# Windowed attention on TensorE: values of four heads in four column tiles, scores of a pair of heads as two row tiles, another order of the work

## The edit

The queries lose their zero padding (`qz` becomes `qs`, without the axis of two). Each head of a pair has 48 rows of its own, at row 0 and at row 64, and its products use those rows alone; the row with the negated maximum exists once in each half. The transposed scores of a pair are six products of 128 columns, in place of three of 256, one bank for each head. The values are multiplied for four heads in one go, the four in four column tiles one after another, in place of two heads in two column tiles. The order of the work in `step` is another, and the stacks are not set to zero at the start.

```diff
-ONES_ROW = 112
+HALF = P // 2
+MAX_ROW = 48
...
-        qz = sb("qz", [P, RING, PAIRS, 2, P], F16)
+        qs = sb("qs", [P, RING, PAIRS, P], F16)
...
-        probs = sb("probs", [P, 4, 3, 2, P], F32)
+        probs = sb("probs", [P, 4, 2, 3, P], F32)
...
-        def flat_pt(p):
-
-            return psum[:].rearrange("p b n -> p (b n)")[:, (2 + 2 * (p % 2)) * 512:(2 + 2 * (p % 2)) * 512 + 3 * 2 * P]
+        def scores_t_banks(p):
+
+            return psum[:, 2 + 2 * (p % 2):4 + 2 * (p % 2), 0:3 * P]
...
-                sp.dma_start(ks[ONES_ROW:ONES_ROW + 1, u, :, :],
-                             k.valid_row[:, :, bass.ds(at, 3 * P)]).then_inc(s_stack[u], 16)
+                for a in range(2):
+                    sp.dma_start(ks[a * HALF + MAX_ROW:a * HALF + MAX_ROW + 1, u, :, :],
+                                 k.valid_row[:, :, bass.ds(at, 3 * P)]).then_inc(s_stack[u], 16)
...
-                sp.dma_start(qz[ONES_ROW:ONES_ROW + 1, u, :, :, :].rearrange("o p a t -> o (p a) t"),
-                             mT[:]).then_inc(s_mrow[u], 16)
+                for a in range(2):
+                    sp.dma_start(qs[a * HALF + MAX_ROW:a * HALF + MAX_ROW + 1, u, :, :],
+                                 mT[a * PAIRS:(a + 1) * PAIRS, :]).then_inc(s_mrow[u], 16)
...
-            for u in range(RING):
-                g_.memset(ks[:, u, :, :].rearrange("p q t -> p (q t)").bitcast(F32), 0.0).then_inc(s_zero, 1)
...
-                    wait(act, s_pv, t * PAIRS + p - 3)
-                    a_.activation(probs[:, p % 4, :, :, :].rearrange("p j a t -> p (j a t)"),
-                                  flat_pt(p), ACT.Exp, scale=SCALE).then_inc(s_exp, 1)
-                    if p == 1 and known(t, -1):
+                    wait(act, s_pv, t * QUADS + p // 2 - 1)
+                    a_.activation(probs[:, p % 4, :, :, :].rearrange("p a j t -> p a (j t)"),
+                                  scores_t_banks(p), ACT.Exp, scale=SCALE).then_inc(s_exp, 1)
+                    if p == 2 and known(t, -1):
                         out_copy(t - 1)
...
-            for u in range(RING):
-                v_.memset(qz[:, u, :, :, :].rearrange("p q a t -> p (q a t)").bitcast(F32), 0.0).then_inc(s_zq, 1)
...
-                nc.tensor.matmul(psum[:, s % 2, 0:3 * P], qz[0:ONES_ROW, u, p, a, :], ks[0:ONES_ROW, u, p, :],
+                rows = slice(a * HALF, a * HALF + MAX_ROW)
+                nc.tensor.matmul(psum[:, s % 2, 0:3 * P], qs[rows, u, p, :], ks[rows, u, p, :],
                                  start=True, stop=True).then_inc(s_sc, 1)
...
                 wait(pe, s_exp, t * PAIRS + p - 1)
                 for j in range(3):
-                    at = (2 + 2 * (p % 2)) * 512 + j * 2 * P
-                    last = nc.tensor.matmul(psum[:, at // 512, at % 512:at % 512 + 2 * P], ks[0:ONES_ROW + 1, u, p, j * P:(j + 1) * P],
-                                            qz[0:ONES_ROW + 1, u, p, :, :], start=True, stop=True)
+                    for a in range(2):
+                        rows = slice(a * HALF, a * HALF + MAX_ROW + 1)
+                        last = nc.tensor.matmul(psum[:, 2 + 2 * (p % 2) + a, j * P:(j + 1) * P], ks[rows, u, p, j * P:(j + 1) * P],
+                                                qs[rows, u, p, :], start=True, stop=True)
                 last.then_inc(s_pt, 1)
...
-            def values(i, u, t, p):
-                if p == 0:
+            def values(i, u, t, q):
+                if q == 0:
                     wait(pe, s_vl[u % 2], (i * 2 + u // 2 + 1) * 16)
                     wait(pe, s_oT, t)
-                wait(pe, s_sel, (t * PAIRS + p + 1) * 2)
+                wait(pe, s_sel, (t * PAIRS + 2 * q + 2) * 2)
                 for j in range(3):
-                    for a in range(2):
-                        s = 2 * p + a
-                        last = nc.tensor.matmul(psum[32 * (s % 4):32 * (s % 4) + VW, 6, (s // 4) * P:(s // 4 + 1) * P],
-                                                vs[:, u % 2, j, a * PAIRS + p, :], probs[:, p % 4, j, a, :],
+                    for n in range(4):
+                        p, a = 2 * q + n // 2, n % 2
+                        last = nc.tensor.matmul(psum[32 * n:32 * n + VW, 6, q * P:(q + 1) * P],
+                                                vs[:, u % 2, j, a * PAIRS + p, :], probs[:, p % 4, a, j, :],
                                                 start=(j == 0), stop=(j == 2), skip_group_check=True)
                 last.then_inc(s_pv, 1)
...
             def step(i, u, t):
                 for p in range(PAIRS):
-                    if p == 0:
-                        scores_t(i, u, t, p)
-                        if known(t, 1):
-                            max_transpose(ahead(i, u, 1)[1], t + 1)
+                    scores_t(i, u, t, p)
+                    if p == 0 and known(t, 1):
+                        max_transpose(ahead(i, u, 1)[1], t + 1)
                     if known(t, 2):
                         for s in (2 * p, 2 * p + 1):
                             scores(*ahead(i, u, 2), t + 2, s)
-                    if p > 0:
-                        scores_t(i, u, t, p)
-                    if p >= 2:
-                        values(i, u, t, p - 2)
-                    elif known(t, -1):
-                        values(*ahead(i, u, -1), t - 1, p + PAIRS - 2)
                     if p == 0 and known(t, -2):
                         project(t - 2)
-                    if p == 1 and known(t, -4):
-                        rank(t - 4)
+                    if p == 1:
+                        if known(t, -1):
+                            values(*ahead(i, u, -1), t - 1, QUADS - 1)
+                        if known(t, -4):
+                            rank(t - 4)
                     if p == 2 and known(t, -3):
                         x_transpose(ahead(i, u, -3)[1], t - 3)
+                    if p in (3, 5, 7):
+                        values(i, u, t, p // 2 - 1)
                     if p == 3 and known(t, -3):
                         gate(t - 3)
-                    if p == 5 and known(t, -1):
+                    if p == 4 and known(t, -1):
                         out_transpose(t - 1)
                     if p == 7 and known(t, -1):
                         att_transpose(t - 1)
```

More of the change, by code:

```diff
@@ L40 @@
 PAIRS = H // 2
+QUADS = H // 4
 VW = DH + 1
@@ L635, in attend @@
         pos_t = sb("pos_t", [P, RING, TOPK], I32)
-        s_zero, s_zq = sem("key_stacks_zeroed"), sem("query_stacks_zeroed")
         s_stack = [sem(f"stacks_loaded{u}") for u in range(RING)]
@@ L693, in load @@
                 t = i * RING + u
-                wait(sp, s_pv, (t - RING) * PAIRS + PAIRS)
+                wait(sp, s_pv, (t - RING) * QUADS + QUADS)
                 at = t * P + (t // NB) * 2 * P
@@ L698, in load @@
                     for to, parts in ((0, 2), (2, 1)):
-                        sp.dma_start(ks[a * 64 + to * DH:a * 64 + (to + parts) * DH, u, :, :],
+                        sp.dma_start(ks[a * HALF + to * DH:a * HALF + (to + parts) * DH, u, :, :],
                                      k.k_stack[a, 0:parts * P, bass.ds(at, 3 * P)].rearrange("(r p) t -> r p t", p=PAIRS))\
@@ L702, in load @@
                     for to, parts in ((0, 1), (1, 2)):
-                        sp.dma_start(qz[a * 64 + to * DH:a * 64 + (to + parts) * DH, u, :, a, :],
+                        sp.dma_start(qs[a * HALF + to * DH:a * HALF + (to + parts) * DH, u, :, :],
                                      k.q_stack[a, 0:parts * P, bass.ds(t * P, P)].rearrange("(r p) t -> r p t", p=PAIRS))\
                           .then_inc(s_stack[u], 16)
-                sp.dma_start(ks[ONES_ROW:ONES_ROW + 1, u, :, :],
-                             k.valid_row[:, :, bass.ds(at, 3 * P)]).then_inc(s_stack[u], 16)
+                for a in range(2):
+                    sp.dma_start(ks[a * HALF + MAX_ROW:a * HALF + MAX_ROW + 1, u, :, :],
+                                 k.valid_row[:, :, bass.ds(at, 3 * P)]).then_inc(s_stack[u], 16)
             def load_mask(i, u):
@@ L718, in load_values @@
                 at = t * P + (t // NB) * 2 * P
-                wait(sp, s_pv, (t - 1) * PAIRS)
+                wait(sp, s_pv, (t - 1) * QUADS)
                 sp.dma_start(vs[:, r, :, :, :].rearrange("p j h w -> p j (h w)"),
@@ L752, in _ @@
             for t in range(3):
-                sp.wait_ge(s_zero, t + 1)
-                sp.wait_ge(s_zq, t + 1)
                 load(0, t)
@@ L759, in _ @@
             load_mask(0, 2)
-            sp.wait_ge(s_zero, RING)
-            sp.wait_ge(s_zq, RING)
             over_tiles(sp, body)
@@ L796, in body @@
                     pr = probs[:, p % 4, :, :, :]
-                    g_.affine_select(out=pr[:, 0, :, :], in_=pr[:, 0, :, :], compare_op=ALU.is_ge, fill=0.0, base=0,
+                    g_.affine_select(out=pr[:, :, 0, :], in_=pr[:, :, 0, :], compare_op=ALU.is_ge, fill=0.0, base=0,
```

(53 more changed lines are left out.)

## The program it belongs to

```python
D_MODEL, NHEAD, WIN = 256, 16, 128          # Dh = 16
qkv = (x @ Wqkv + bqkv).reshape(B, S, 3, H, Dh)
...
# each block of 128 queries sees the block before it, its own and the one after it
kwin = jnp.concatenate([kp[:, :, :-2], kp[:, :, 1:-1], kp[:, :, 2:]], axis=3)
vwin = jnp.concatenate([vp[:, :, :-2], vp[:, :, 1:-1], vp[:, :, 2:]], axis=3)
scores = jnp.einsum('bhnqd,bhnkd->bhnqk', qb, kwin) * scale
mask = (jnp.abs(kpos - qpos) <= W) & (kpos >= 0) & (kpos < S)
scores = jnp.where(mask[None, None], scores, jnp.float32(-1e+30))
attn = jax.nn.softmax(scores, axis=-1)
out = jnp.einsum('bhnqk,bhnkd->bhnqd', attn, vwin)
...
return out @ Wout + bout
```

## Baseline

| | us |
|---|---|
| time, median of 3 runs | 1288.67 (1288.1 to 1291.13) |
| span of the profiled execution | 1283.4 |
| its own busy time: TensorE matmuls | 1061.0 (83%) |
| TensorE weight loads | 746.8 (58%) |
| VectorE | 782.5 (61%) |
| ScalarE | 540.5 (42%) |
| GpSimd | 514.2 (40%) |

### One profiled run, no edit

The page is one execution under the profiler, slowest core; times in us unless marked ns, Lnnn a source line. Parts: engine busy times, 40 slices in busy tenths (PEclk is TensorE's granted clock), DMA queues, the critical chain, the costliest instruction groups (busy, mean ns, idle before and its releaser), DMA issues. The chain is left out here.

```text
span 1283.4 us, 34537 instructions
## 1 busy us (share of the span) xinstructions
PE 1061.0 (83%) x9912; PEld 746.8 (58%) x9913; DVE 782.5 (61%) x2792; ACT 540.5 (42%) x966; POOL 514.2 (40%) x880
## 2 busy tenths in 40 slices
PE   1778747999998989899899920999999999999992
PEld 0333322555555555555555610888888888888782
DVE  6677756678876777777678642454445445544541
ACT  2545531555554545555455610434334333433330
POOL 6433421455555555555456730122232222222222
PEclk9886875999999999999899955999999999999996
DMA  6677873344443434444344113122223222322222
GB/s 210 208 260 257 279 218 101 91 105 117 115 110 96 114 95 115 116 111 111 91 112 108 61 42 125 26 46 45 43 44 49 45 41 45 49 45 41 45 38 25
DMA packets 146109, 128.21 MB, mean 100 GB/s; under 512 B 39785, under 2 KB 140265, under 8 KB 145900
## 3 DMA queue, kind: packets, MB, share of 16 engines
q1 hardware_dynamic: 129740, 103.31, 28.8%
q0 software_dynamic: 16288, 24.03, 10.1%
HBM read 83.83 MB, written 43.32 MB: 99 GB/s over the span
## 5 line engine op out<-in xcount | busy, mean ns | idle before, releaser
L900 DVE CUSTOM_DVE_ANT_0 junk<-psum,masks 128x384 bf16<-128x384 f32 x512 | 276.9, 550 | 74.3 <-PE psum L1109 68.2
L861 ACT ACTIVATE probs<-psum 128x768 f32<-128x768 f32 x256 | 207.2, 810 | 231.9 <-PE psum L1123 229.7
L1414 POOL DMA_INDIRECT out<-y,token x78 | 124.6, 1598 | 374.0 <-DVE y L1456 248.1
L1433 ACT ACTIVATE gel<-psum,b_col 128x256 f32<-128x256 f32 x312 | 130.7, 470 | 276.5 <-PE psum L1515 276.5
L1529 PE MATMUL psum<-w,h 128*128 x1872 | 210.9, 273 | 11.2 <-issue 11.1
L1135 PE MATMUL psum<-probs,vs 128*17 128x128 f32 x3072 | 216.7, 277 | 3.3 <-POOL probs L799 2.6
L1515 PE MATMUL psum<-xT_e,w 128*128 128x256 f16 x1872 | 213.0, 274 | 2.8 <-ACT xT_e L1426 2.8
L1109 PE MATMUL psum<-ks,qz 112*128 112x384 f16 x512 | 150.7, 345 | 65.0 <-DVE mT L905 23.5
L1529 PEld LDWEIGHTS psum<-w,h 128*128 128x128 f16 x1872 | 180.0, 98 | 37.6 <-issue 16.9
L797 POOL TENSOR_SCALAR_AFFINE_SELECT probs<-probs 128x256 f32<-128x256 f32 x256 | 108.2, 423 | 227.9 <-ACT probs L861 224.7
L1515 PEld LDWEIGHTS psum<-xT_e,w 128*128 x1872 | 184.1, 98 | 25.4 <-issue 3.2
(11 more groups left out here) (159 smaller groups left out, 1200.4 us busy)
## 6 DMA issues: line engine op xcount, KB each, us to landing
w_in<-w SPq DMA_DIRECT2D x32, 512.0 KB, 5.8
vs<-v_rows SPq DMA_DIRECT2D x32, 408.0 KB
ks<-k_stack SPq DMA_DIRECT2D x64, 192.0 KB
xin<-x_lists SPq DMA_DIRECT2D x39, 260.0 KB, 2.6
ks<-k_stack SPq DMA_DIRECT2D x64, 96.0 KB
v_rows<-v_t SPq DMA_DIRECT2D x8, 544.0 KB, 5.4
pe_xs<-pe_tab SPq DMA_DIRECT2D x32, 128.0 KB, 5.1
h_rows<-h_t SPq DMA_DIRECT2D x32, 128.0 KB, 4.3
```

What stands on the lines that cost most here:

```text
L861: a_.activation(probs[:, p % 4, :, :, :].rearrange("p j a t -> p (j a t)"), flat_pt(p), ACT.Exp, scale=SCALE).then_inc(s_exp, 1)
L900: v_.tensor_tensor_reduce(out=junk[:, s % 2, :], in0=psum[:, s % 2, 0:3 * P], in1=masks[:, r, :], scale=1.0, scalar=-3.0e38, op0=ALU.add, ...
L1414: nc.gpsimd.indirect_dma_start(k.out, bass.IndirectOffsetOnAxis(token[:, u, h:h + 1], 0), y[:, u, h, :], None, compute_op=ALU.add).then_in ...
L1433: nc.scalar.activation(gel[:, u, f, :], psum[:, 2 + f // 2, (f % 2) * SLOT:(f % 2 + 1) * SLOT], ACT.Gelu_apprx_tanh, bias=k.b1_col[:, bass ...
```

## On the chip

Change in run time: +6.4%.

The changed kernel takes 1370.93 us (median of 4 runs, 1363.61 to 1379.31), against 1288.38 us for the kernel before in the same comparison: 1.064 times as long, 95% interval 1.059 to 1.068. VectorE, ScalarE and GpSimd are busy as long as they were (785.8, 537.2 and 511.2 us); TensorE is busy 1041.7 us, 19 us less.

The account below looks back on a forecast made before the run. With TensorE cut to 10.7 us per block, VectorE was to bound the loop: 12.8 + 1.2 + 1.0, about 15.0 us, 2.1 us less; 65 us over 31 blocks plus 2 or 3 us gave 1222 us, range 1194 to 1262.

Parts of the forecast that it names:

- The values at half the time per head: Attention loop, TensorE: four column tiles make 8 x 0.77 us into 4 x 0.77, 3.1 us less per block.
- the transposed scores in parallel: Attention loop, TensorE: row tiles run a pair's two transposed products side by side, 0.26 us for 0.42, 1.3 us less per block.
- so I give it little: "It": the slower case in the attention loop, falling clock and tiles that don't overlap, about 1320 us; slower overall 0.05.
- The whole sum: Attention loop, per block: VectorE 12.8 us plus 1.2 and 1.0 us, about 15.0 us, 2.1 us less than before.
- The prediction's way to the slower side: Attention loop: clock falls towards 0.5 with TensorE 70% busy and tiles don't overlap, over 17 us a block, about 1320 us.
- the 15.0 us of the sum for a block: Attention loop: forecast time of one block of queries, 12.8 + 1.2 + 1.0 us, where it took about 17.1 us.
- the two score banks: After odd steps, values and next transposed scores outlast VectorE's maximum: about 0.3 us four times, 1.2 us per block.
- the turn of a block: Between blocks: transposing the maxima, negating and the first score keep about 1.0 us of VectorE's idle time per block.
- The zeroing: Before the first load: stacks no longer zeroed, 2 or 3 us gained.

## Review

### Why the prediction was wrong

The prediction was 1222 us, faster, with a range of 1194 to 1262 us. The changed kernel took 1371 us against 1288 us, 6.4% more.

**The main cause** is TensorE's clock. With both kinds of tiles its granted clock in the attention loop is 0.58 to 0.74, in place of 0.98, and the products there take up to nearly twice their time: the 24 records of four heads' values took 0.85 us at the high level and 1.48 us at the low one, and occupied TensorE 0.78 us and 1.41 us until its next operation. Two runs show that this, and not a cost of the tiles themselves, makes the loss. In the order of before both kinds of tiles took 1379.6 us. With the score products alone put over 112 rows of the array in place of 48, it took 1277.0 us; with 36 unused 128x128 products added per block, 1285.3 us. The clock from 350 to 450 us was 0.55, 0.93 and 0.93. Both edits give TensorE more work, and each made the kernel over 90 us faster. With both kinds of tiles in the new order no run brought the clock of any 100 us of the loop above 0.86, so for the changed kernel itself the share of the clock in the loss is not measured.

**The values at half the time per head, the transposed scores in parallel.** Right. A quad's values were to take 0.77 us and occupied 0.78 us (from the start of the first to the start of the next operation) where a pair's had; the transposed scores took 0.18 us, better than the estimate of 0.26 us. This holds at the high clock. The Trainium skill says in "TensorE: Matmul & The Clock Gate", "Part 3: Packing small matmuls — row/col tiling", that products in different tiles of the array run at the same time; the trace agrees, with 24 records in the time of 12.

**"In this loop idle gaps are short and the clock has held 0.98, so I give it little."** This is the step that failed. The whole sum took its times from the high clock of the loop before and carried them over to a loop with less work for TensorE. The gaps did not save it: in the order of before, with both kinds of tiles, no wait of TensorE from 215 to 700 us was longer than 1.9 us, where the kernel before had some of 2.7 us, and the clock was at 0.55 from 350 to 450 us. The clock had held 0.98 with TensorE 78% busy when the column tiles came alone, and 0.93 with 77% when the new order came alone, with gaps of up to 1.6 us before one transpose. Either kind of tiles alone left the clock nearly where it was (row tiles alone 1277.3 us, column tiles alone 1264.2 us, mean clocks 0.917 and 0.921, before 0.928). Both together did not, and the two gains of 11 and 24 us turned into a loss of 91 us in the order of before.

What exactly held the clock up stays open. Two things changed together: the time that TensorE works in a block, and the rows of the array that its products use. Over 48 rows, in two row tiles, the two score products of a pair occupied TensorE 0.17 us; over 112 rows, 0.42 us. So putting the scores over 112 rows also added up to 2.0 us of work to a block (an estimate, 8 x 0.25 us). The unused products kept TensorE busy 2.7 us in a block, over all 128 rows, and did the same for the clock. No run changed the rows at equal time. In the order of before, five kernels kept 0.90 or more in every 100 us from 250 to 650 us, and each gave TensorE more work in a block than the one whose clock fell, so the time alone could explain them too. The order of the work bears on the clock as well: with the scores over 112 rows it was 0.93 from 350 to 450 us in the order of before and 0.67 in the new one.

The Trainium skill says in "TensorE: Matmul & The Clock Gate", "Part 1: The HAM clock gate", that the gate follows how busy TensorE has been recently. The trace agrees that the clock is at one of two levels and that added work brings it back. But the busy share of the profile does not tell the level by itself: from 405 to 415 us the changed kernel's TensorE was busy 90% of the time at 1.2 GHz, and column tiles alone left it 78% busy at a clock of 0.98.

**The low level makes TensorE look busy.** Products take up to nearly twice their time at the low level, so TensorE fills its own gaps (84% busy at a clock of 0.55, both kinds of tiles in the order of before), and VectorE waits for scores: in the changed kernel it idled 50.3 us for them in 200 us, against 22.1 us before. The prediction's way to the slower side had a falling clock with TensorE 70% busy, at about 1320 us, and gave all slower outcomes together 5 chances in 100; but it tied the time to tiles that don't overlap. They overlapped, and the kernel was slower still.

**The order.** The prediction had no term for it. It costs something by itself: with the products of before it took 1317.2 us, 2.2% more than before. Put one step earlier, the transpose of the outputs waits for the gate's exponential, 17.0 us in 200 us in the changed kernel, and the transpose of the normalised rows waits 9.1 us. With both kinds of tiles this cost doesn't show on top: 1370.9 us with the new order, 1379.6 us with the old. With 112 rows for the scores it does: 1349.6 us with the new order, 1277.0 us with the old, and here the clock was lower too. How waits and clock share the time in the changed kernel is not settled: with unused products before the two waiting transposes its mean clock rose from 0.796 to 0.842 and the time, of a single run, stayed at 1372.5 us. Moving the one transpose back took its wait away and made the kernel slower, 1389.9 us at a mean clock of 0.756; that isn't explained.

**The size of the gain, had the clock held.** No kernel here came to the 15.0 us of the sum for a block. Column tiles alone, at a clock of 0.98, took 16.3 us for a block, against 17.2 us before in the same stretch. VectorE was busy 13.0 us of it, where the sum had 12.8 us; its idle time was 3.3 us, not the 2.2 us that were allowed for the two score banks and the turn of a block. That kernel has no row tiles, so it is not the whole change at a high clock; both kinds of tiles with the scores over 112 rows took 16.7 us for a block. The best kernel measured here was 24 us faster than before, where about 66 us were forecast.

**The zeroing.** The first maximum started at 188.7 us, not 190.0 us: 1.3 us gained by the changed kernel there, not 2 or 3 us.

### What to carry to other kernels

Before TensorE's products are packed tighter, ask whether enough work stays to hold its clock up: in this kernel either saving alone left the clock up, and both together brought it down. A sum of times read at the high clock no longer holds once the clock falls. Read the granted clock by stage beside the busy share; a TensorE that is 84% busy at 0.55 is a slowed one. Where the clock has fallen, try a few unused products before taking the tiles back, and when an edit is meant to change one thing, such as the rows, check in the trace that the time of work stayed. When an order is changed, look at each of TensorE's operations for the engine that now has to be there first.

### What the runs showed of the hardware that was not expected

- With both kinds of tiles, in the order of before, the scores over 48 or over 112 rows made a mean clock of 0.755 or 0.900 and 1379.6 or 1277.0 us. The 112 rows also made the work longer, so rows and time are not told apart.
- In two row tiles the two score products of a pair, 384 columns each, occupied TensorE 0.17 us; over 112 rows, in the same order and with the same other products, 0.42 us.
- From 350 to 450 us column tiles with zero-padded products held the clock at 0.98; with row tiles besides, without padding, it was at 0.55 in the same order.
- Unused products can make a kernel faster: 36 per block, 94 us less.
- They can also cost: where they were added to both kinds of tiles in the order of before, four waits of up to 3.7 us without a releaser stood before the transposed scores from 350 to 650 us (11.6 us in all). They ended at 404.11, 475.99, 542.12 and 609.38 us, once in four blocks, which is one round of the loop in the program; what makes them was not tested.
